# A four-part reordering in a graph network kernel: the last attention group, the relation counts, the expansion planes and the weight rests

### What does this kernel compute?

```python
# attention layer, three times
e = leaky_relu(alpha_s[src] + alpha_d[dst], 0.2)
m = segment_max(e, dst)
ex = exp(e - m[dst])
alpha = ex / (segment_sum(ex, dst)[dst] + 1e-16)
out = segment_sum(h[src] * alpha[:, :, None], dst) + b
x = layernorm(x + out)             # after the third layer
# relation layer, twice
seg = dst * 65 + edge_type
agg = segment_sum(x[src], seg); cnt = segment_sum(1, seg)
conv = einsum('nrd,rdk->nk', agg / maximum(cnt, 1), W_r) + x @ W_root + b
h = relu(conv) + relu(h @ res_W + res_b)
```

### Which lines change?

Four things move. (1) In the last group of each attention layer the one-hots of the group and the first half of the looked-up values are made ahead of the logits' scan, and TensorE transposes the logits ahead of the second half of the older group's sums, three steps of which stand before the transposed maxima and five behind; the matmuls that add nothing go from 12 to 6. (2) The planes for both expansions are made in two lots, tiles 0 to 7 and tiles 8 to 24, with the scaling of the layer norm (or the relu and residual) inside each lot. (3) In the first relation layer the counts are made two halves ahead of the one-hots that use them. (4) Three of the four subtractions that split the relation weights go from GpSimd to VectorE, two of them between the chain of sums and the wait for the ends, one behind the reading of the accumulators; the attention bias of the third layer is added to x early, which takes one wide operation away.

```diff
--- before.py
+++ after.py
@@ -62,6 +62,7 @@
 EARLY = 3 * ENDS
 FIRST_TILES = 12
 LOTS = (0, 13), (13, TILES)
+PLANES = (0, 8), (8, TILES)
 EIGHTS = (0, 8), (8, 16), (16, 24), (24, TILES)
 MSG = HEADS + D + 2 * HEADS
 LOOK = 2 * HEADS
@@ -420,7 +421,7 @@
             def __init__(self, l):
                 self.w = signal(f"rel{l}_w")
                 self.vec = signal(f"rel{l}_vec")
-                self.inp = signal("exp_in", l)
+                self.inp = signal("exp_in", len(PLANES) * l)
                 self.xs, self.tr, self.xT = (signal("exp_" + k, TILES * l) for k in ("xs", "turned", "xT"))
                 self.mm = signal("exp_made", 9 * TILES * l)
                 self.out_v = signal("exp_out_v", 6 * TILES * l)
@@ -687,12 +688,10 @@
                         in_=ends_out[:, b, :], in_offset=None).then_inc(r.ends_written.sem, 16)
 
 
-            for n, c in enumerate(w_halves):
-                pool.wait_ge(w_cast, n + 1)
-                pool.tensor_tensor(w_full[:, c], w_full[:, c], w_part[0][:, c], ALU.subtract).then_inc(w_rest, 1)
-            for n, c in enumerate(w_halves):
-                pool.wait_ge(w_cast, n + 3)
-                pool.tensor_tensor(w_part[2][0:D, c], w_full[0:D, c], w_part[1][0:D, c], ALU.subtract).then_inc(w_rest, 1)
+            pool.wait_ge(w_cast, 3)
+            pool.wait_ge(w_rest, 2)
+            c = w_halves[0]
+            pool.tensor_tensor(w_part[2][0:D, c], w_full[0:D, c], w_part[1][0:D, c], ALU.subtract).then_inc(w_rest, 1)
             for _, r in rels:
                 gather_chunks(r, rel_table)
             gather_chunks(gin, x_table)
@@ -898,6 +897,8 @@
                 ex.inp.wait(act, 1)
 
                 def parts_out(t, zeroth=False):
+                    if isinstance(t, int) and t == 2:
+                        ex.inp.wait(act, 2)
                     if not zeroth:
                         ex.tr.wait(act, t)
                     act.copy(x3s[:], x3[:, bass.ds(t, 1), :].squeeze(1)).then_inc(ex.xs.sem, 1)
@@ -1135,8 +1136,8 @@
                     ins.then_inc(r.ends_T.sem, 1)
                     r.ends_ready.wait(pe, 1)
 
-                def add(i, a, h):
-                    to = places(0, i * 2 + h)
+                def add(i, a, h, steps=range(HALF), to=None):
+                    to = to or places(0, i * 2 + h)
                     if h == 0:
                         r.hot.wait(pe, i + 1)
                         r.weighed.wait(pe, i + 1)
@@ -1145,15 +1146,16 @@
                             r.ends_kept.wait(pe, i)
                         if isinstance(i, int) and i == ADD - 1:
                             turn_ends()
-                    for k in range(HALF):
+                    for k in steps:
                         s = h * HALF + k
                         pe.matmul(flat[:, bass.ds(to[k], D + 2 * HEADS)], edge_hot[:, a, s, :], msg[:, a, s, HEADS:],
                                   start=False, stop=False, skip_group_check=True)
                         ins = pe.matmul(ends_ps[:, 4 * s:4 * s + 4], msg[:, a, s, :],
                                         pick_ends[:, bass.ds(i * RUN + s, 1), :].squeeze(1),
                                         start=True, stop=True, skip_group_check=True)
-                    if h == 1:
+                    if h == 1 and s == RUN - 1:
                         ins.then_inc(r.summed.sem, 1)
+                    return to
 
                 def body(i, b, j, peeled, last=False):
                     first = isinstance(i, int) and i == 0
@@ -1161,11 +1163,13 @@
                         add_nothing(8)
                         add(i - 1, (b - 1) % 2, 0)
                         look(i * 2, 0)
-                        add(i - 1, (b - 1) % 2, 1)
+                        r.hot.wait(pe, i + 1)
                         turn_logits(i, b, j)
                         look(i * 2 + 1, 1)
+                        to = add(i - 1, (b - 1) % 2, 1, range(3))
                         turn_maxima(i)
-                        add_nothing(12)
+                        add(i - 1, (b - 1) % 2, 1, range(3, HALF), to)
+                        add_nothing(6)
                         return
                     if isinstance(i, int) and i == ITERS - 2:
                         add_nothing(12)
@@ -1221,14 +1225,16 @@
                     return
                 if counting:
                     look(0, 0)
+                    look(1, 1)
                 with pe.Fori(0, LOADS // PARTS) as i:
                     for b in range(PARTS):
                         if counting:
-                            look(i * PARTS + (b + 1), (b + 1) % 2)
+                            look(i * PARTS + (b + 2), b % 2)
                         add(i * PARTS + b, b % 2, b, i * (16 * HALF) + 16 * HALF)
                 for half in range(LOADS - 1, HV):
-                    if counting and half + 1 < HV:
-                        look(half + 1, (half + 1) % 2)
+                    if counting and half == LOADS - 1:
+                        for h in range(half + 2, HV):
+                            look(h, h % 2)
                     if half == LOADS - 1:
                         keep_busy(16)
                     if half == HV - 1:
@@ -1587,7 +1593,7 @@
 
             n_norm = [0]
 
-            def layernorm(n):
+            def layernorm(n, scaled=True):
 
                 s = small[:, :, 0:TILES]
                 cent = w1
@@ -1604,7 +1610,8 @@
                 v.tensor_scalar(s[:, 1], s[:, 1], 1.0 / D, EPS, ALU.mult, ALU.add).then_inc(var_ready, 1)
                 v.wait_ge(std_ready, n)
                 then(v.reciprocal(s[:, 2], s[:, 1]))
-                then(v.tensor_tensor(x[:], cent, s[:, 2].unsqueeze(2).broadcast_to(wide), ALU.mult))
+                if scaled:
+                    then(v.tensor_tensor(x[:], cent, s[:, 2].unsqueeze(2).broadcast_to(wide), ALU.mult))
 
             def in_parts(m, homes):
 
@@ -1695,6 +1702,21 @@
                 def body(i, b, j, peeled, last=False):
                     a, first = b % 2, isinstance(i, int) and i < 2
 
+                    def hot_ends():
+                        if not first:
+                            r.summed.wait(v, i - 1)
+                        v.tensor_tensor(edge_hot[:, a], iota_ps.unsqueeze(1).broadcast_to([P, RUN, P]),
+                                        node_sum[:, bass.ds(i * RUN, RUN)].unsqueeze(2).broadcast_to([P, RUN, P]),
+                                        ALU.is_equal).then_inc(r.hot.sem, 1)
+
+                    def take_looked(h):
+                        r.looked.wait(v, i * 2 + (h + 1))
+                        v.tensor_reduce(of_dst[:, h * HALF:(h + 1) * HALF, :], looked_ps.rearrange("p s (m c) -> p s c m", m=3),
+                                        X, ALU.add).then_inc(r.of_dst.sem, 1)
+
+                    if last:
+                        hot_ends()
+                        take_looked(0)
                     r.logits_T.wait(v, i + 1)
                     then(v.tensor_tensor_scan(run_max[:, ::-1], joins_back[:, bass.ds(i, 1)].squeeze(1), logits_ps[:, ::-1],
                                               -BIG, ALU.add, ALU.max))
@@ -1702,6 +1724,8 @@
 
                     if r.layer == 0 and isinstance(i, int) and i == DEEP:
                         relation_planes()
+                    if r.layer == 2 and isinstance(i, int) and i == 1:
+                        then(v.tensor_tensor(y[:], x[:], gat_bias[:, 2, :].unsqueeze(1).broadcast_to(wide), ALU.add))
                     if isinstance(i, int) and i == SCAN:
                         chain_maxima(0, EARLY, SCAN - 1)
                     if isinstance(i, int) and i == ADD - 1:
@@ -1709,18 +1733,13 @@
                         then(v.memset(gains[:, :, 0:EARLY], 0.0))
                         chain_sums(0, EARLY, row_gains)
                     for h in range(2):
-                        r.looked.wait(v, i * 2 + (h + 1))
-                        v.tensor_reduce(of_dst[:, h * HALF:(h + 1) * HALF, :], looked_ps.rearrange("p s (m c) -> p s c m", m=3),
-                                        X, ALU.add).then_inc(r.of_dst.sem, 1)
+                        if h == 1 or not last:
+                            take_looked(h)
                         if not last:
                             nxt = 2 * b + 2 + h
                             turn_hot(r, i * 2 + (2 + h), h, nxt % ROWS, j * 2 + (nxt // ROWS + 1))
-                        if h == 0:
-                            if not first:
-                                r.summed.wait(v, i - 1)
-                            v.tensor_tensor(edge_hot[:, a], iota_ps.unsqueeze(1).broadcast_to([P, RUN, P]),
-                                            node_sum[:, bass.ds(i * RUN, RUN)].unsqueeze(2).broadcast_to([P, RUN, P]),
-                                            ALU.is_equal).then_inc(r.hot.sem, 1)
+                            if h == 0:
+                                hot_ends()
 
                     r.of_dst.wait(v, i * 2 + 2)
```

(42 more changed lines are left out.)

### Where does the old version spend its time?

One profiled execution on the slowest core, in us unless ns is written; L12 is line 12 of the kernel. 1 busy time (PEld: TensorE's weight loads), 2 busy tenths in 40 slices (PEclk: granted clock), 3 DMA queues, 4 the chain that ended last, 5 costly groups with the idle time before them and its releaser, 6 DMA issues.

```text
span 4176.6 us, 54898 instructions
## 1 busy us (share of the span) xinstructions
PE 2557.9 (61%) x15413; PEld 2209.5 (53%) x15451; DVE 2085.4 (50%) x4717; ACT 370.2 (9%) x1011; POOL 2648.6 (63%) x2751
## 2 busy tenths in 40 slices
PE   7678774666665666749444458633334666556666
PEld 5578763666654666624444444333333666456654
DVE  7555434334443333465556565422227666387743
ACT  1000000000000000035000004200000000000001
POOL 4777755777737777710777760377775777577771
PEclk7555555555565555569555559755556777677767
DMA  2222212222212222329422217511111111111110
GB/s 55 62 60 63 60 39 62 55 54 57 56 47 54 56 54 54 69 120 383 92 53 52 51 34 302 207 27 26 26 26 33 31 30 29 29 32 30 27 26 12
DMA packets 175237, 275.38 MB, mean 66 GB/s; under 512 B 88577, under 2 KB 91097, under 8 KB 162613
## 3 DMA queue, kind: packets, MB, share of 16 engines
q0 software_dynamic: 87552, 94.95, 12.6%
q1 hardware_dynamic: 85977, 177.49, 12.3%
q10 hardware_dynamic: 1584, 1.28, 0.2%
HBM read 161.45 MB, written 110.86 MB: 65 GB/s over the span
## 4 chain that ended last, share of the span: by engine, by line
POOL 58%; issue 20%; PE 15%; DVE 4%; DMA 2%; ACT 1%; POOLq 0%; SPq 0%; DVEq 0%; ACTq 0%
POOL ring L668 31%; POOL ring L650 24%; PE ps L1300 7%; POOL arena L650 3%; PE ps L1216 2%; PE ps L1150 2%; PE ps L980 1%; PE ps L985 1%; PE ps L969 1%; DMA ring<-x_table,idx_now 1%; PE ps L1152 1%; PE ps L1314 0%; DMA gat_nodes<-ends_table 0%; DMA ring<-rel_table,idx_now 0%; PE ps L959 0%
## 5 line engine op out<-in xcount | busy, mean ns | idle before, releaser
L650 POOL DMA_INDIRECT ring<-gat_table,idx_now x1120 | 1071.4, 957 | 404.7 <-issue 340.7
L1216 PE MATMUL ps<-ring,onehot 128*128 x3328 | 666.0, 383 | 941.1 <-DMA ring<-rel_table,idx_now 530.0
L1216 PEld LDWEIGHTS ps<-ring,onehot 128*128 128x128 f32 x3328 | 632.0, 292 | 980.5 <-issue 980.3
L668 POOL DMA_INDIRECT ring<-rel_table,idx_now x782 | 748.1, 957 | 593.4 <-ACT idx_now L876 356.0
L1150 PE MATMUL ps<-arena 128*128 128x80 f32 x2496 | 834.2, 438 | 62.4 <-issue 60.8
L668 POOL DMA_INDIRECT ring<-x_table,idx_now x694 | 662.6, 955 | 267.0 <-issue 208.8
L1150 PEld LDWEIGHTS ps<-arena 128*128 128x128 f32 x2496 | 661.7, 324 | 75.5 <-issue 75.0
L1152 PEld LDWEIGHTS ps<-pick_ends,arena 128*88 128x88 f32 x2496 | 502.6, 260 | 0.0
L1152 PE MATMUL ps<-pick_ends,arena 128*88 128x4 f32 (+1 forms) x2496 | 458.0, 254 | 0.0
L1564 DVE TENSOR_SCALAR onehot<-iota,node_of,count 128x128 f32<-128x128 f32 x832 | 224.0, 372 | 393.4 <-PE ps L1216 385.6
L1842 DVE TENSOR_SCALAR arena<-ps,tile_code 128x512 bf16<-128x512 f32 x550 | 367.1, 737 | 0.3 <-DVE gat_nodes L1872 0.2
(11 more groups left out here) (316 smaller groups left out, 2500.6 us busy)
## 6 DMA issues: line engine op xcount, KB each, us to landing
arena<-node_rows SPq DMA_DIRECT2D x208, 256.0 KB, 3.2
rel_table<-arena SPq DMA_DIRECT2D x48, 1056.0 KB, 4.0
rel_table<-arena SPq DMA_DIRECT2D x48, 1024.0 KB, 3.9
ring<-gat_table,idx_now POOLq DMA_INDIRECT x1120, 2.5
ring<-rel_table,idx_now POOLq DMA_INDIRECT x782, 2.4
ring<-x_table,idx_now POOLq DMA_INDIRECT x694, 2.4
arena<-in_L_gnn_W SPq DMA_DIRECT2D x4, 1040.0 KB, 8.6
gat_nodes<-ends_table SPq DMA_DIRECT2D x3, 1000.0 KB, 4.8
```

The lines of the kernel that those rows point to most:

```text
L650: pool.indirect_dma_start(out=rows_at(r, i, b)[:, k, :], out_offset=None, in_=gat_table, in_offset=bass.IndirectOffsetOnAxis(ap=idx_now[:, ...
L668: pool.indirect_dma_start(out=rows[:, b * HALF + k, :], out_offset=None, in_=table, in_offset=bass.IndirectOffsetOnAxis(ap=idx_now[:, b, k ...
L1216: ins = pe.matmul(flat[:, bass.ds(to[k], D)], onehot[:, q, k, :], rows_flat[:, bass.ds(row[k], D)], start=False, stop=False, skip_group_ch ...
```

### How long did it take before?

| | before |
|---|---|
| time, median of 3 (range) | 4178.83 us (4173.57 to 4180.07) |
| profiled execution: its time / its span | 4178.87 us / 4176.6 us |
| TensorE matmul busy | 2557.9 us (61%) |
| VectorE busy | 2085.4 us (50%) |
| GpSimd busy | 2648.6 us (63%) |
| chain of waits that ended last | GpSimd 58%, issue 20%, TensorE 15%, VectorE 4%, DMA 2% |
| mean granted TensorE clock | 0.601 of full speed |

### What was expected?

GpSimd's gather issue was taken to bound the middle of every stage. Tails 10.5, third layer to expansion 6, planes 10 and counts 5.5 us sum to 32, less 3 for slow-clock sums: 4150 us, 8 in 10 between 4138 and 4163.

### Did it help?

Run time went down by 0.53%.

The changed kernel took 4155.12 us (median of 4 runs, 4150.66 to 4164.95), the kernel before 4178.99 us (median of 4, 4173.57 to 4180.07). The ratio is 0.9947, with a 95% interval of 0.9933 to 0.9961: 24 us less, between 16 and 28. Most of the missing time lies at the ends of the three later gather stages, whose code the change leaves alone: from GpSimd's last gather to VectorE's first read of the sums they took 12.3, 12.2 and 15.9 us in the trace before and 15.7, 16.7 and 16.9 us here, 8.9 us more in all.

The account below looks back on a forecast made before the run.

Parts of the forecast that it names:

- GpSimd's gathers bound the middle of every stage: Middle of every stage: GpSimd's gather issue, 58% of the chain of waits, stays the bound; only seams between stages pay.
- Planes: Ahead of each expansion: 8 of 25 tiles first, TensorE starts 6 us sooner, 5 us of each stay: 10 us.
- Subtractions and bias: Third layer to expansion: held small operations freed, a wide operation gone, a subtraction joins VectorE's path: net 6 us.
- Tails: End of each attention layer: logits transposed about 4.5 us sooner, 3.5 us kept per layer, 10.5 us for three.
- The rival that the prediction named: Last attention sums: fewer idle matmuls keep TensorE's clock low, some 6 us three times; whole case 4185 us; no separate chance.
- Counts: First relation layer's end: look and wait taken out from between the last halves' sums for two of them, about 5.5 us.

### Why was the prediction right on the whole, and where a step failed?

The forecast was 4150 us, 29 us less than before; 4155.1 us came out, 24 us less, inside the range of 4138 to 4163. That the two gains lie so close owes something to luck: of four parts, two gave more than forecast and two gave less, and by the traces they add up to 19 us, not 29. The main cause of the gain is VectorE's work between the stages, not the tails of the attention layers (the end of each, from ScalarE's copy of the last group's logits to its last copy of the step ends). The three bf16 planes of the expansions' input, made in two lots, tiles 0 to 7 first, gave 6.2 us ahead of each expansion, and the weights' subtractions and the bias moved off the stretch behind the third layer gave 6.8 us. With the planes alone put back into one lot the kernel took 4168.0 us, 12.9 us more.

**GpSimd's gathers bound the middle of every stage, so only the ends of the stages can pay: right.** In the first relation stage it took 496.25 us from its first gather to its last before and 496.19 us after; the other stages kept theirs within 1.4 us. The gain lies in the seams between the stages.

**Planes, 10 us forecast: right in kind, too low.** The forecast said that TensorE would start 6 us sooner in each expansion and lose 1 us of it, as VectorE copies the first products out of PSUM only behind the second lot. VectorE did so, 7.15 us behind ScalarE's first copy of a plane. But nothing was lost by it that the traces show: the first gather came 147.9 us behind that copy with one lot and 148.0 us with two, on average over all traces. So 12.4 us was gained.

**Subtractions and bias, 6 us forecast: right.** Three of the four subtractions that split the relation weights went from GpSimd to VectorE, and the attention bias was added early. The stretch from VectorE's first read of the accumulators to the norm's reciprocal fell from 29.3 to 22.5 us. With all subtractions back on GpSimd it was 27.6 us: 5.1 of the 6.8 us are theirs, and the rest answers to the wide operation of 1.8 us that the early bias took away. The terms inside differ a little from the forecast, which allowed for one small operation still held and 2.4 us of a subtraction: no small one was held, and the subtraction, which began beside the end of GpSimd's, took 3.2 us. Two small operations of VectorE, 0.37 us each when alone, had taken 4.3 us each beside GpSimd's subtractions and ended with them; the reads of the accumulators, whose first input lies in PSUM, took 2.50 us for five both beside GpSimd and without it. The Trainium skill, "SBUF — State Buffer", "SBUF: two separate sides", calls the port pair that the two engines share an exclusive lock, held for a whole instruction, that a VectorE operation with two SBUF inputs also needs. The trace agrees: the two held operations took 4.29 and 4.28 us beside GpSimd instructions of 4.3 us each, and the operations with a PSUM input were not held.

**Tails, 10.5 us forecast: this step failed.** The new order transposes the last group's logits before the second half of the older group's sums, and puts six idle matmuls (they add nothing and keep TensorE busy) in place of twelve ahead of the last sums. The forecast kept 3.5 us per layer at the start of the last sums, and set no more than 3 us against the lower clock for the whole kernel. The front of the tail came out nearly so: over 15 layers of five traces with the new order the transpose ran 1.59 us behind the copy of the logits, over 6 layers of two traces with the old order 5.85 us, 4.3 us sooner where 4.5 was forecast. The exponential came 8.5 us behind the copy against 12.3. The last sums, which wait also for the five older steps and the idle matmuls, started 12.5 us behind it against 14.8: 2.3 us were kept, not 3.5. These are means of layers that differ by some us (the exponential came 6.9 to 11.1 us behind the copy with the new order, 8.9 to 14.7 with the old).

What the forecast had wrong is the length of the last 16 steps. With the new order they took 11.6 us, all at half the clock, in 9 of the 15 layers, 8.5 us in 4, and 6.2 us in 2, on average 10.0 us; with the old order they took 6.2 to 6.5 us in 5 of 6 and 8.5 in one, on average 6.6. The whole tail came to 22.5 us on average with the new order and 21.4 with the old, so it grew by 1.1 us per layer. With the old order alone put back the kernel took 4156.5 us, 1.3 us more: the tails gave nothing that can be measured, where 10.5 us was forecast. The rival that the prediction named, a low clock for the last sums, is what happened in most layers; it was priced at some 6 us a layer, where it cost 5.4, and held too unlikely. With twelve idle matmuls in the new order the last sums ran in 6.2 to 6.7 us in all three layers, and the tails took 20.2 us each. That shows what the clock costs, and that the six idle matmuls fewer brought the low clock about; that twelve of them make the whole kernel faster was not shown, as this kernel took 4158.7 us.

The Trainium skill, "TensorE: Matmul & The Clock Gate", "What's actually happening", says that the low clock is the default and that activity releases it. The traces agree behind twelve idle matmuls, where the clock was high for all or nearly all of the last sums in 8 layers of 9. Behind six they differ from it in 9 layers of 15: TensorE was busy through all 11.4 us of the last sums, and the granted clock stayed at 0.50, the 1.2 GHz level, throughout. There the measurement decides.

**Counts, 5.5 us forecast: the term was too large; it measured 2.9.** In the first relation layer VectorE counts the edges that share a node and a relation, and TensorE looks up, by 16 matmuls for each 8 steps, what these counts need. The forecast took two such looks, with their waits, out of the gaps between the last sums. With the counts put back one step, the stretch from GpSimd's last issue to the read of the sums was 21.9 us, against 19.0. The looks did leave the gaps. What the forecast missed is where they went: both now stand ahead of the last gathered sums, the second waits for a count on VectorE, and the 16 idle matmuls behind it held the sums until 7.4 us behind the last issue. With 2 in place of the 16 the sums started 3.4 us behind it, but 48 matmuls then took 10.5 us at the low clock, and the stretch shrank only to 18.6 us; that kernel took 4153.2 us, not told apart from the changed one.

**The account.** Planes 12.4, subtractions and bias 6.8, counts 2.9: 22 us by the traces, less 3 us that the tails cost on average, 19 us. The measured 24 us, with 16 to 28 as its interval, holds that. The two profiled executions, before and after, differ by 13.7 us, and there too the stretches can be added up: 22.0 us gained by the planes, the subtractions with the bias and the counts, 1.3 us lost in the tails, and 8.9 us lost at the ends of the second relation stage and the two edge stages, whose code is the same. The other 2 us are spread over the rest.

Putting the planes back cost 13 us and the old tails 1, as the traces say; putting the subtractions back cost 10 where its stretch says 5, and the counts 8 where theirs says 3. Each of these times carries an interval of 6 to 7 us either way, and the changed kernel's one of 6, so a difference of two is good to 8 or 9 us (an estimate from these intervals). That all but excludes the 10.5 us of the tails, but does not tell 10 from 5 or 8 from 3. Whether anything but noise stands behind those two is open: the kernels before of both sessions took 4177.7 to 4179.0 us, so it isn't the session; the number of stage ends that fell to the low clock in each run could do it, but a trace shows one run only.

### What carries over to other kernels?

Idle matmuls ahead of a short, critical run of matmuls are part of its cost and of its speed: before shifting them or cutting their number, price the work behind them at either clock, and give the low clock its share of the likeliest case, not only of the tail of the range. Where a stage begins behind one engine's wide operations, make the first tiles' share of them first; the backlog that this leaves costs nothing if the engine is idle enough in the stage to catch up. Small operations that take ten times their usual time beside another engine's work are a stall: here moving the other work gave 5.1 us, though it put a subtraction of 3.2 us on VectorE's own path.

### What was not expected of the hardware?

The granted clock at the ends of the stages decides some 3 to 4.5 us each time, though the sums there are the same: those of the plain edge stage took 12.1 to 12.4 us from the last issue to the read in four traces, at a granted clock of 0.98 to 1.00, and 15.3 to 16.7 us in the other four, at 0.69 to 0.72. Here is that stretch with the old order of the tails and in the changed kernel:

```profile
3598.82:3610.93 12.11, 10.41 (x77) 8.34 (x75) 3.32 (x17) 0.00 (x0) 0.94 (x1) 1.00 0.04 7
3602.55:3619.23 16.68, 15.05 (x77) 12.78 (x75) 3.32 (x17) 0.00 (x0) 0.94 (x1) 0.69 0.03 5
```

Whether the change has a part in it is open. In the second relation stage, whose gathered sums it leaves alone too, the kernel before and the one with 2 idle matmuls took 12.3 and 12.1 us, and the other six kernels 15.4 to 15.8, with one trace of each.

In the trace with 2 idle matmuls, whose first relation sums ran at the low clock, the window of the first 48 of those matmuls shows it throughout, with TensorE busy all the while:

```profile
2473.70:2484.00 10.30, 10.30 (x49) 10.30 (x50) 9.15 (x30) 0.00 (x0) 0.00 (x0) 0.50 0.01 2
```
